# Sums over the states of a selective scan: identity matmuls replaced by accumulating 128x128 transposes that are turned back once per pair

### What is the reference?

```python
def mamba_forward(x, W_in, conv_w, conv_b, W_x, W_dt, b_dt, A_log, D, W_out):   # 256 channels, 16 states
    u, res = jnp.split(x @ W_in, 2, axis=-1)
    u = jax.nn.silu(conv(u, conv_w) + conv_b)
    delta_r, Bm, Cm = jnp.split(u @ W_x, [dt_rank, dt_rank + n], axis=-1)
    delta = jax.nn.softplus(delta_r @ W_dt + b_dt)
    deltaA = jnp.exp(jnp.einsum('bld,dn->bldn', delta, A))
    deltaB_u = jnp.einsum('bld,bln,bld->bldn', delta, Bm, u)
    def step(h, inp):
        h = dA_t * h + dBu_t
        y_t = jnp.einsum('bdn,bn->bd', h, c_t)      # the sum over the states
        return (h, y_t)
    ys = lax.scan(step, h0, xs)
    y = (y + u * D) * jax.nn.silu(res)              # the gate
    return y @ W_out

h = layernorm(x) * (1 + ca) + sa
x = x + ga * mamba_forward(h, ...)
h = layernorm(x) * (1 + cb) + sb
x = x + gb * attention_and_ffn(h)                   # 2 layers, 8 heads, window of 64
```

### What was edited?

Before, a state's sum is two matmuls of 512 columns that pass the weighed tile through the identity and add it onto the banks `yp`, by channel half. After, it is eight transposes of 128x128 blocks, with the blocks of the tile as weights and the identity as the moving operand, which add onto the banks. So the banks hold the sum turned (tokens on the partitions), one bank per sequence of the pair. Once per pair ScalarE copies both banks to `z` (`keep_y`), and eight further transposes turn them back (`turn_y`), for the first pair into the banks `pA, pB`, for the second into `yp`. The gate reads those banks. In the order of VectorE `tail_gate(0)` stands behind the next scan, and `tail_gate(LAST)` behind `norm_sums(0, 1)`; GpSimd's and TensorE's parts of the first pair's tail stand a step later too. The whole diff but for declarations:

```diff
+        def turned_banks(pair):
+
+            return (pA, pB) if pair < LAST else yp
...
             weigh(1, 1)
-            tail_gate(0)
             low_part(1, w1_whole, w1, 0)
             weigh(1, 2)
+            tail_gate(0)
             weigh(1, 3)
...
+            def keep_y(e):
+
+                act.wait_ge(y_done, e * STATE + STATE)
+                after(act, out_done, e)
+                for b in range(2):
+                    act.activation(z[:, b, :], yp[b][:, :], ACT.Copy).then_inc(y_kept, 1)
...
             keep_c(1, 1)
+            keep_y(0)
             decay(1, 4)
...
             keep_query(0, 0)
+            keep_y(LAST)
             keep_v(0, 0)
...
             def tail_gate(e):
 
-                dve.wait_ge(y_done, e * STATE + STATE)
-                after(dve, out_done, e)
+                dve.wait_ge(y_turned, e + 1)
                 for k in range(HALVES):
                     last = dve.scalar_tensor_tensor(z[:, k, :], us[e][:, k, :], skip_d[:, k:k + 1],
-                                                    yp[k][:, :], ALU.mult, ALU.add)
+                                                    turned_banks(e)[k][:, :], ALU.mult, ALU.add)
                 last.then_inc(yd_done, 1)
...
             add_bias()
+            scan(1, 3)
             tail_gate(0)
-            scan(1, 3)
             product(1, 4)
             scan_half(1, 4, 0)
             scan_half(1, 4, 1)
+            scan(1, 5)
             tail_residual(0)
-            scan(1, 5)
...
+            norm_sums(0, 1)
             tail_gate(LAST)
-            norm_sums(0, 1)
...
             def reduce_state(pair, n):
 
                 if n == 0:
-                    after(pe, yd_done, pair)
+                    after(pe, y_kept, 2 * pair)
...
-                for k in range(HALVES):
-                    last = pe.matmul(seqs(yp[k][:, :]), ident[:, :], hst[n % RING][:, :, k, :],
-                                     start=(n == 0), stop=(n == STATE - 1))
+                for b in range(2):
+                    for t in range(2):
+                        for k in range(HALVES):
+                            at = t * INNER + k * 128
+                            last = pe.matmul(yp[b][:, at:at + 128], hst[n % RING][:, b, k, t * 128:(t + 1) * 128],
+                                             ident[:, :], start=(n == 0 and at == 0), stop=(n == STATE - 1),
+                                             is_transpose=True, skip_group_check=True)
                 last.then_inc(y_done, 1)
+
+            def turn_y(pair):
+
+                pe.wait_ge(y_kept, 2 * pair + 2)
+                if pair < LAST:
+                    pe.wait_ge(b1_done, 3)
+                    pe.wait_ge(duT_done, 2 * pair + 4)
+                banks = turned_banks(pair)
+                for b in range(2):
+                    for t in range(2):
+                        for k in range(HALVES):
+                            at = t * INNER + k * 128
+                            last = pe.transpose(banks[k][:, b * SEQ + t * 128:b * SEQ + (t + 1) * 128],
+                                                z[:, b, at:at + 128], ident[:, :])
+                last.then_inc(y_turned, 1)
...
             broadcast_b(1, 4)
+            turn_y(0)
             reduce_state(1, 0)
             reduce_state(1, 1)
             broadcast_c(1, 3)
-            tail_out(0)
             spread_product(1, 5)
             broadcast_b(1, 6)
+            broadcast_c(1, 4)
+            tail_out(0)
+            reduce_state(1, 2)
             tail_center(0)
-            broadcast_c(1, 4)
-            reduce_state(1, 2)
...
             turn_key(0, 0)
+            turn_y(LAST)
             query_key(1, 0, 0)
             scores_near(0)
             tail_out(LAST)
```

More of the change, by code:

```diff
@@ L181, in block_kernel @@
             sem(n) for n in "diag bt_made bt duT_made duT scan_half peBu".split()]
-        z_last = sem("z_last")
+        y_kept, y_turned = sem("y_kept"), sem("y_turned")
         s_hi, s_lo = sem("s_hi"), sem("s_lo")
@@ L186, in block_kernel @@
         s_set_pool = sem("s_set_pool")
-        s_x = [[sem(f"s_x{i}{h}") for h in range(2)] for i in range(PAIRS)]
+        s_x = [[sem("s_x00"), sem("s_x01")], [None, sem("s_x11")]]
         s_out = [sem("s_out0"), sem("s_out1")]
@@ L1337, in tail_gate @@
                     dve.wait_ge(yd_done, e + 1)
-                    dve.tensor_tensor(z[:, :, :], z[:, :, :], sr[e][:, :, :], ALU.mult).then_inc(z_last, 1)
+                    dve.tensor_tensor(z[:, :, :], z[:, :, :], sr[e][:, :, :], ALU.mult).then_inc(z_done, 1)
             def tail_residual(e):
@@ L1815, in tail_out @@
                     pe.wait_ge(b1_done, 3)
-                pe.wait_ge(*((z_done, e + 1) if e < LAST else (z_last, 1)))
+                pe.wait_ge(z_done, e + 1)
                 after(pe, hn2_done, e)
```

### What does the profiler show before the change?

How to read it: one execution, slowest core, us unless ns; L and a number is a source line. 1 busy time by engine, 2 the same in 40 slices (tenths; PEclk the granted TensorE clock), 3 DMA queues, 4 the chain that set the end, 5 groups by cost and what they waited for, 6 DMA issues and landing times.

```text
span 344.9 us, 8712 instructions; the slowest of 8 cores (340.6 to 344.9 us)
## 1 busy us (share of the span) xinstructions
PE 324.1 (94%) x3253; PEld 227.0 (66%) x3253; DVE 276.9 (80%) x497; ACT 259.3 (75%) x520; POOL 202.4 (59%) x242
## 2 busy tenths in 40 slices
PE   8899899999899999999789999999999999998875
PEld 6676455544565445555568787887878878786754
DVE  1688886887988999899889899798997988975612
ACT  2767775979765558647697998989989898897633
POOL 4009796689999899975567545375453752430000
PEclk9899999999989999999999999999999999999986
DMA  6927000000000000000000000000000000000000
GB/s 127 224 86 241 4 3 2 2 0 2 2 2 0 2 4 2 2 0 0 2 3 2 2 2 0 3 3 0 2 3 2 1 3 3 17 0 18 2 15 15
DMA packets 10648, 6.91 MB, mean 20 GB/s; under 512 B 4865, under 2 KB 9583, under 8 KB 10607
## 3 DMA queue, kind: packets, MB, share of 16 engines
q1 hardware_dynamic: 10007, 6.10, 6.8%
q0 software_dynamic: 304, 0.13, 0.4%
q10 hardware_dynamic: 296, 0.13, 0.1%
HBM read 5.96 MB, written 0.52 MB: 19 GB/s over the span
## 4 chain that ended last, share of the span: by engine, by line
PE 34%; ACT 8%; issue 8%; POOL 2%; DVE 0%; POOLq 0%; ACTq 0%
PE bank L1949 10%; PE dbu L1989 7%; PE bank L2107 4%; PE bank L2088 3%; PE bank L2154 3%; ACT pr L958 3%; PE dbu L2032 2%; PE dbu L2049 2%; PE dbu L2013 1%; PE bank L2115 1%; ACT kT L926 1%; ACT vs L948 1%; PE bank L2116 1%; ACT sqk L909 1%; ACT a_rstd L979 1%
## 5 line engine op out<-in xcount | busy, mean ns | idle before, releaser
L551 POOL TENSOR_TENSOR hst<-hst,cs 128x1024 f32<-128x1024 f32 x30 | 70.5, 2358 | 11.8 <-ACT cs L745 5.5
L1942 PE MATMUL bank<-hst,ident 128*128 128x512 f32 x128 | 60.8, 602 | 0.3 <-POOL hst L551 0.3
L736 ACT ACTIVATE dA<-delta,a_neg 128x510 f32<-128x510 f32 x64 | 42.1, 710 | 13.0 <-DVE hst L1294 7.6
L958 ACT ACTIVATE pr<-dbu,nb,rn 128x128 f32<-128x128 f32 x128 | 48.3, 465 | 4.0 <-DVE nb L1425 3.1
L1949 PE MATMUL bank<-wqkv,hT 128*128 128x512 f32 x144 | 48.0, 443 | 0.9 <-DVE rot_b L1398 0.9
L1305 DVE TENSOR_TENSOR_SCAN hst<-dA,dbu 128x1024 f32<-128x1024 f32 x16 | 36.6, 2286 | 11.1 <-PE dbu L1915 9.6
L590 POOL TENSOR_TENSOR rot_a<-rot_a,rot_b 128x512 f32<-128x512 f32 x32 | 40.9, 1280 | 7.6 <-DVE rot_b L1398 6.6
L1942 PEld LDWEIGHTS bank<-hst,ident 128*128 128x128 f32 x128 | 23.8, 190 | 22.6 <-issue 20.4
L1294 DVE TENSOR_TENSOR_SCAN hst<-dA,dbu 128x512 f32<-128x512 f32 x32 | 37.4, 1208 | 1.1 <-PE bank L1942 0.6
L1949 PEld LDWEIGHTS bank<-wqkv,hT 128*128 128x128 f32 x144 | 25.2, 189 | 7.6 <-DVE rot_b L1398 2.2
L623 POOL TENSOR_TENSOR hf<-a_hf,hf 128x256 fp32r<-128x256 f32 x8 | 5.8, 731 | 38.6 <-DVE a_hf L1462 38.6
(11 more groups left out here) (215 smaller groups left out, 726.8 us busy)
## 6 DMA issues: line engine op xcount, KB each, us to landing
wqkv_whole<-in_wqkv SPq DMA_DIRECT2D x2, 768.0 KB, 7.8
w_whole<-in_w SPq DMA_DIRECT2D x2, 341.0 KB
w_conv<-in_conv_w SPq DMA_DIRECT2D x1, 512.0 KB, 8.6
wo<-in_wo SPq DMA_DIRECT2D x1, 512.0 KB
out<-so SPq DMA_DIRECT2D x4, 128.0 KB, 1.9
xin<-in_x SPq DMA_DIRECT2D x2, 128.0 KB, 3.4
w_in<-in_W_in SPq DMA_DIRECT2D x1, 256.0 KB, 6.4
wmod<-in_wmod SPq DMA_DIRECT2D x1, 256.0 KB, 4.2
```

The lines of the kernel that those rows point to most:

```text
L551: pool.tensor_tensor(tile, tile, seqs(cs[weighed_before(g) % 2][:, :]).unsqueeze(2).broadcast_to([128, 2, HALVES, SEQ]), ALU.mult).then_in ...
L736: last = act.activation(dA[r][:, :, k, 1:], seqs(delta[pair][:, k, :])[:, :, 1:], ACT.Exp, scale=a_neg[:, k, n:n + 1])
L958: last = act.activation(pr[hp][:, k, :], sc[hp][:, k * 128:(k + 1) * 128], ACT.Exp, scale=rn[e % 2][t][:, h:h + 1], bias=nb[hp][:, k:k + 1])
L1942: last = pe.matmul(seqs(yp[k][:, :]), ident[:, :], hst[n % RING][:, :, k, :], start=(n == 0), stop=(n == STATE - 1))
```

### How long did it take before?

| | |
|---|---|
| time, median of 3 runs | 346.4 us (345.97 to 348.81) |
| profiled execution, span of the slowest core (core 6) | 344.9 us (cores 340.6 to 344.9 us) |
| busy, TensorE / its weight loads | 324.1 us (94%) / 227.0 us (66%) |
| busy, VectorE | 276.9 us (80%) |
| busy, ScalarE | 259.3 us (75%) |
| busy, GpSimd | 202.4 us (59%) |
| granted TensorE clock, median of each die | 0.986 and 0.983 |
| DMA moved | 6.91 MB, nearly all in the first 40 us |

### Faster or slower?

Change in run time: +1.2%.

The changed kernel takes 350.7 us (349.62 to 351.03), against 346.3 us before on the same chip: 1.0125 times as long, 95% interval 1.0099 to 1.0151. The forecast was 342.2 us, faster.

The account below looks back on a forecast made before the run. The prediction took TensorE to be full in the recurrence, with VectorE and GpSimd close behind. From 346.4 us it took 5.5 us for VectorE's waits and added 1.3 us for the second pair's tail: 342.2 us, range 338.0 to 346.5 us.

Parts of the forecast that it names:

- The work saved on TensorE: In the recurrence, each state's sum gives back about 1.0 us, some 32 us over 32 states, less 1.8 us for turning back.
- The 5.5 us to be had from VectorE's waits: Recurrence, 42 to 146 us: of 8.4 us that VectorE's odd-state scans waited for TensorE's products, 5.5 us come back.
- The first pair's tail has slack: After the first pair's sums: the tail has slack, so no time was added for it.
- The second pair's tail, 1.3 us: After the second pair's last sum: two copies (about 1.2 us) and eight transposes (0.9 us), partly hidden, add 1.3 us.
- No change of the granted clock: TensorE's granted clock, 1.00 in both stretches read, was expected not to change, at a load that only falls.
- The strongest way to the other side: GpSimd paces the recurrence, gain 1 us; copies wait in ScalarE's order, second tail loses 4 us: 349.4 us; no own chance.

### Why was the prediction wrong?

The prediction took 5.5 us off for VectorE's waits for TensorE, added 1.3 us for the second pair's longer tail, said that the first pair's tail has slack and that the clock would not change, and came to 342.2 us. The kernel took 350.7 us instead of 346.3 us.

**What made it slower.** The turned sum has to be turned back, and this delays both tails. The first pair's tail was moved in the order to make room, and there it stalls the recurrence; the second pair's is longer by the copies and the turning. The cheaper sums themselves bring almost nothing. The pieces, each measured alone: with only the first tail's order changed in the kernel before, 347.9 against the 346.2 us that the kernel before took beside it, so +1.7 us (1.1 to 2.5 us); the second tail, from the last state weighed to the layer-norm result, 21.79 against 19.94 us, so +1.85 us, and 19.93 us again when the second pair alone was computed in the old way (348.4 us); half of the sums' work left out of the kernel before, 345.7 us, so some -0.6 us (0.0 to -1.2 us). Together 1.7 + 1.85 - 0.6 = 2.95 us of the 4.4 us. Counted on the median core of all runs in place of the slowest, the order alone costs 2.65 us and the half sums give 0.6 us, together with the tail 3.9 us, and the loss is 3.05 us. That the pieces add up is an assumption, and it comes out to within 1.5 us.

**Point by point.**

*The work saved on TensorE was right in size for a sum, and the end hardly saw it.* A state's eight transposes took 1.04 us in the trace after (1.88 us for the matmuls before), TensorE's busy time fell by 18 us. The Trainium skill, Perfetto Trace Analysis, section Transposes, says that a transpose should be done as one and not as an ordinary matmul, because special logic skips the arithmetic. No kernel here does one transpose both ways; the trace shows the same tile summed in 1.04 us by transposes and in 1.88 us by ordinary matmuls through the identity. That is a time of TensorE, which was not what had to be saved.

*The 5.5 us to be had from VectorE's waits: the term that was most wrong.* By the scan of the second pair's state 5 the changed kernel was 1.9 us ahead (72.74 against 74.65 us from the first odd scan), and from state 7, behind the step that follows, to the last state weighed only 0.4 us more was gained. VectorE's 8.4 us of waits for TensorE's products, from which the term was taken, were summed over a stretch that has two parts. In the second half of the second pair's states two scans of odd states were already 6.2 to 6.7 us apart, and in that time VectorE's own product and scans take 1.23 + 2.33 + 2.29 = 5.85 us; VectorE was busy 9.47 of 10 us at 120 us before and after, to the digit, and GpSimd 9.63 and 9.64 us. In the first part, up to 95 us, the waits in part changed their name: on the slowest cores the scans waited 2.9 us for TensorE's products where they had waited 6.0 us, and 3.0 us for ScalarE's decays where they had waited 1.5 us. With half of the sums left out altogether, and no turning back, the recurrence ended only 1.55 us earlier, and 1.2 us if the earliest cores are compared. The latest core, whose clock was 0.50 to 0.61 from 92 to 104 us, gained nothing.

*"The first pair's tail has slack" was the step that turned the sign.* The forecast gave no reason for the slack. Whatever time the tail's result has, it stands in front of other work. Every engine works in written order: GpSimd's half of the gate stood behind a weight split that waits for ScalarE (2.83 us) and behind one weighing; TensorE stood in the output projection until it came; the next state's sum stood behind the projection, and VectorE's next scan needs the ring tile that this sum frees. The time between two odd scans there grew from 6.2 to 9.6 us. With only this order on the kernel before, at full clock, it grew to 9.0 us, and the kernel took 347.9 us. With GpSimd's gate put back ahead of the split and nothing else in the changed kernel, its start moved from 108.1 to 104.9 us on the slowest core of each, the recurrence ended 2.5 us earlier and the time fell from 350.7 to 349.2 us; a part of that came from the projection's meeting a higher clock there. Moving VectorE's residual alone, in whose line the profile shows the 3.57 us, brought no more than 0.6 us (350.2 us): VectorE then waited 3.28 us one instruction later for the sum. The line that waits is not the place to mend.

*The second pair's tail, 1.3 us, was right in kind and too small.* It was 1.85 us. The copies and the transposes took 1.09 and 1.04 us, close to what was put down; but the transposes started 1.3 us after the copies had ended (156.11 against 154.83 us), behind other work in TensorE's order. Counted from the last state weighed, the gate starts 2.9 us later; the 1.1 us that lay before between its end and the projection hid a part, and the projection is 1.9 us later.

*"No change of the granted clock" was wrong, and it has some part in the loss, though not the main part.* Over all cores and runs it was 0.987 before and 0.970 after; with half of the sums left out it was 0.976, so less work for TensorE lowers it without any transposes in the sums. Before, on the slowest core, TensorE was busy 4.00 of 4 us in 80 to 84 us and 1.00 was granted after it; in the changed kernel it was busy 1.73 of 4 us, and then 0.50 was granted for 84 to 88 us, the lower of the two levels, 1.2 GHz. The Trainium skill, TensorE: Matmul & The Clock Gate, Part 1 (The HAM clock gate), says that the array's default is the throttled state and that activity lifts it. By that rule a change which empties TensorE between its bursts can halve its speed in the next one. The trace agrees on this core; another core was busy 1.32 of 4 us there and kept 1.00.

Where the low clock struck, work came later: the two cores whose clock was low around 84 us reached the last odd scan of the first pair 50.5 us after the first odd scan, the six others after 49.7 us. Longer stretches delayed more: the core at 0.50 to 0.61 from 92 to 104 us scanned the second pair's state 5 at 75.7 us, the seven others at 72.2 to 73.1 us. Inside the stalled step the output projection took 3.75 us on four cores, 1.88 us before. In the two kernels with added zero matmuls the step took 8.8 to 9.7 us where the clock stayed at 1.00 and 11.6 to 12.0 us where it fell. But the clock doesn't make the loss. With TensorE's load put back by matmuls that add zero the clock was 0.985 again and the time 350.3 us; and the kernel with the order alone showed the step, 9.0 us, with the projection at full clock.

How much of the 4.4 us the clock makes was not isolated by a run, since every filler that raised it also took TensorE's time. The time is that of the slowest core, and the low stretches fall at other times on each core: over all runs the slowest core lay 2.95 us above the median core in the changed kernel, 1.8 us before, 1.15 us with the load put back and 0.85 us with the order alone. The growth from 1.8 to 2.95 us would be most of what the three pieces leave over. But a low mean clock does not widen the cores in each kernel: with GpSimd's gate put back (0.971) the distance was 1.7 us, and with the residual moved (0.970) 1.85 us. So this part stays open.

*The strongest way to the other side was named, with 349.4 us.* It said that GpSimd paces the recurrence and the gain shrinks to 1 us, which is near the 0.6 us that leaving out half of the sums brought; it put the loss of 4 us into the second tail, where 1.85 us were found. The rest sat in the first tail, so that its time came near the measured one in part by luck.

### What carries over to other kernels?

The worth of a cheaper step on a full engine is what the next engine can use: compare the pace of the stage, interval by interval, with the busy time of the second-busiest engine, before summing up waits. When an operand is made later, ask of each in-order engine what stands behind the instruction that will wait for it, not only who needs the result. A change that leaves TensorE partly idle is to be priced with the granted clock of its next burst, on all cores: the two stretches read for the forecast had 1.00, and between them the clock fell on five of eight cores even before (0.58 to 0.75 in 100 to 104 us).

### What did the runs show of the hardware that was not expected?

In the changed kernel the granted clock fell after a stretch in which TensorE was still working, with no stop longer than 1.7 us: 1.73 of 4 us busy, then 0.50 granted. It did not fall there on every core: another core of the same execution was busy less, 1.32 of 4 us, with stops as long, and kept 1.00. Windows of that core, 80 to 84 and 84 to 88 us:

```profile
80.00:84.00 4.00, 1.32 (x11) 0.86 (x8) 3.86 (x3) 3.67 (x5) 4.00 (x2) 1.00 0.00 0
84.00:88.00 4.00, 3.61 (x95) 2.72 (x97) 3.73 (x3) 1.87 (x4) 4.00 (x3) 1.00 0.02 4
```

At the lower level the work takes twice the time: the output projection 3.75 us against 1.88 us. And float32 transposes add onto a PSUM bank like matmuls do, at 1.04 us for eight blocks of 128x128 with a new weight load for each, no slower than those that overwrite (1.04 us for the eight that turn back).
